# Self attention of a one-layer decoder: masked key copies ahead of masked query and value copies, and one division for two units from a PSUM stretch across two banks

## The edit

In the self layer ACT and DVE make the four masked key copies at step 0 and the two masked query copies at step 1 (before: queries at step 0, keys at step 1), and the copies made last carry the semaphore. ACT copies the values (`vh`) after the masked copies of step 1 in place of before them. In the self layer two units share one stretch of PSUM that begins 272 elements before the end of bank 4 and ends 272 elements into bank 5, and DVE divides both at once at every second step; there is one such stretch, so the first `values` of a pair waits for the division of the pair before. In cross attention the layout of PSUM and the order of the work stay as they are.

```diff
@@ -47,7 +47,8 @@
         self.wq, self.wk, self.wv, self.wo = w
         self.qclasses = 4 if cross else 2
 
-        self.class_slots = {1: (0, 1, 2, 3), 3: (4, 5), 4: (6, 7)} if cross else {0: (0, 1), 1: (4, 5, 6, 7)}
+        self.class_slots = {1: (0, 1, 2, 3), 3: (4, 5), 4: (6, 7)} if cross else {0: (4, 5, 6, 7), 1: (0, 1)}
+        self.last_classes = list(self.class_slots.values())[-1]
         self.masks = 8 if cross else 0
         self.qscale = IWS * float(np.float32(self.dk ** -0.5))
 
@@ -267,6 +268,11 @@
 
         first_tables = CHUNKS[1] + 2
 
+        def halves(la, pair, width):
+
+            start = 4 * 512 + pair % 2 * 512 if la.cross else 5 * 512 - HB * width
+            return psum[:, start:start + 2 * HB * width]
+
         def vsrc(la, b2_, jp):
             return M0[S * b2_:S * b2_ + S, :].rearrange("p (n j c d) -> p n j c d", j=2, c=2, d=la.dk)[:, :, jp]
 
@@ -625,13 +631,9 @@
                     n = g * la.nh + u
                     quad, half = us[u]
                     pe.wait_ge(s["ph"], n + 1)
-                    if not la.cross:
-                        wait(pe, s["nm"], n - 1)
-                        dst = PVB[u % 2]
-                    else:
-                        if u % 2 == 0:
-                            wait(pe, s["nm"], g * (la.nh // 2) + u // 2 - 1)
-                        dst = PVB[u // 2 % 2][:, u % 2 * HB * W:]
+                    if u % 2 == 0:
+                        wait(pe, s["nm"], g * (la.nh // 2) + u // 2 - (1 if la.cross else 0))
+                    dst = halves(la, u // 2, W)[:, u % 2 * HB * W:]
                     if early:
                         early()
                     if u == 0:
@@ -644,7 +646,7 @@
                     m.then_inc(s["pv"], 1)
 
                 def AT(g, i):
-                    pe.wait_ge(s["nm"], (g + 1) * (la.nh // 2 if la.cross else la.nh))
+                    pe.wait_ge(s["nm"], (g + 1) * (la.nh // 2))
                     pe.wait_ge(s["klo"], min(g + 3, G) if isinstance(g, int) else g + 3)
                     for t in range(GT):
                         m = nc.tensor.transpose(M1[:, t * P:(t + 1) * P], at[i][:, t, :], ident[:])
@@ -906,7 +908,7 @@
                         k = la.masks + c + (0 if src is qh else 4)
                         m = nc.scalar.activation(dst[:, :, c, :], src[:].rearrange("p (b s) -> p b s", b=GB), ACT.Copy,
                                                  scale=cst[:, k:k + 1])
-                    if part[-1] == 7:
+                    if part == la.last_classes:
                         m.then_inc(s["kz"], 1)
 
                 def vh(g, i):
@@ -954,8 +956,6 @@
                         if follow:
                             if u == slot(la, "QK"):
                                 qkh(g + 1, 1 - i)
-                            if u == slot(la, "V"):
-                                vh(g + 1, 1 - i)
                         if u == slot(la, "AT") and not first_group(g):
                             ah(g - 1)
                         if route and u == slot(la, "HIGH"):
@@ -969,20 +969,22 @@
                                 ch(g + 2, i)
                         if follow and u in la.class_slots:
                             classes(g + 1, 1 - i, la.class_slots[u])
+                        if follow and u == slot(la, "V"):
+                            vh(g + 1, 1 - i)
 
                 def opening(last_out):
 
-                    of_q, *of_k = la.class_slots.values()
+                    first_part, *parts_left = la.class_slots.values()
                     xh(0, 0)
                     if la.cross:
                         ch(0, 0)
                     qkh(0, 0)
-                    classes(0, 0, of_q)
+                    classes(0, 0, first_part)
                     if la.cross:
                         last_out()
                         vh(0, 0)
                         act.wait_ge(w_split, G)
-                    for part in of_k:
+                    for part in parts_left:
                         classes(0, 0, part)
                     if not la.cross:
                         vh(0, 0)
@@ -1118,15 +1120,15 @@
                 def norm(g, u, i):
 
                     quad, half = us[u]
-                    many = 2 * HB if la.cross else HB
+                    many = 2 * HB
                     dve.wait_ge(s["pv"], g * la.nh + u + 1)
-                    n = g * (la.nh // 2) + u // 2 if la.cross else g * la.nh + u
-                    k = (u // 2 if la.cross else u) % 2
-                    raw = PVB[k][:, 0:many * W]
+                    n = g * (la.nh // 2) + u // 2
+                    k = u // 2 % 2
+                    raw = halves(la, u // 2, W)
                     recip = rc[k][:, 0:many]
                     nc.vector.reciprocal(recip, raw.rearrange("p (b jc e) -> p b jc e", b=many, jc=4)[:, :, :, la.dk]).then_inc(s["rc"], 1)
                     dve.wait_ge(s["rc"], n + 1)
-                    ts = slice(0, GT) if la.cross else slice(half * 2, half * 2 + 2)
+                    ts = slice(0, GT)
                     for c in range(2):
                         for b2_ in range(2):
                             rows = slice(S * c, S * c + S)
@@ -1173,7 +1175,7 @@
                             if tables:
                                 whole(0, lead[1][:, GT * E:])
                             keep(g - 2, i, p - 1, lead[1])
-                        if not la.cross or u % 2 == 0:
+                        if u % 2 == 0:
                             if u > 0:
                                 norm(g, u - 1, i)
                             elif not first:
@@ -1212,17 +1214,17 @@
 
                 def opening(last):
 
-                    of_q, *of_k = la.class_slots.values()
+                    first_part, *parts_left = la.class_slots.values()
                     xl(0, 0)
                     if la.cross:
                         cl(0, 0)
                         last["norm"]()
                     qkl(0, 0)
-                    classes(0, 0, of_q)
+                    classes(0, 0, first_part)
                     if la.cross:
                         last["al"]()
                         dve.wait_ge(w_split, G)
-                    for n, part in enumerate(of_k):
+                    for n, part in enumerate(parts_left):
                         classes(0, 0, part)
                         if la.cross and n == 0:
                             last["stats"]()
```

## The program it belongs to

```python
def _L0_attn_ref(src, Wq, bq, Wk, bk, Wv, bv, Wo, bo):
    HEAD = 8
    BLOCK = 64
    ...
    q = (src @ Wq + bq).reshape(B, nb, bs, H, dk)
    k = (src @ Wk + bk).reshape(B, nb, bs, H, dk)
    v = (src @ Wv + bv).reshape(B, nb, bs, H, dk)
    scores = jnp.einsum('bnqhd,bnkhd->bhnqk', q, k) * dk ** (-0.5)
    probs = jax.nn.softmax(scores, axis=-1)
    out = jnp.einsum('bhnqk,bnkhd->bnqhd', probs, v).reshape(B, S, D)
    return out @ Wo + bo
...
x = _layernorm(x + _L0_attn_ref(x, ...), axis=-1)
x = _layernorm(x + _L0_xattn_ref(x, ctx_1024, ctx_1024, mask, ...), axis=-1)
x = _layernorm(x + _L0_ffn_ref(x, ...), axis=-1)
```

## Where the time went without the edit

| | |
|---|---|
| median of 3 runs | 1133.26 us (1129.27 to 1133.63) |
| the profiled execution | 1124.15 us, its span 1122.4 us |
| PE busy | 927.0 us (83%) |
| PE weight load busy | 825.1 us (74%) |
| DVE busy | 810.6 us (72%) |
| ACT busy | 710.5 us (63%) |
| POOL busy | 432.4 us (39%) |
| mean granted TensorE clock | 0.914 of full |

### Its profile

How to read it: one execution, slowest core, us unless ns; L and a number is a source line. 1 busy time by engine, 2 the same in 40 slices (tenths; PEclk the granted TensorE clock), 3 DMA queues, 4 the chain that set the end, 5 groups by cost and what they waited for, 6 DMA issues and landing times. The chain is left out here.

```text
span 1122.4 us, 30856 instructions
## 1 busy us (share of the span) xinstructions
PE 927.0 (83%) x11092; PEld 825.1 (74%) x11093; DVE 810.6 (72%) x2368; ACT 710.5 (63%) x1194; POOL 432.4 (39%) x527
## 2 busy tenths in 40 slices
PE   2888878788879998989898988786049999999991
PEld 1777767777758887878787876675049999999990
DVE  3688789787966888878887887556726766767771
ACT  3666676666658776767676665442027787777871
POOL 3123334242420111111111115434635767677673
PEclk9988899888969999999999998868569999999996
DMA  5960000000010000000010000000132232232210
GB/s 160 199 102 20 9 19 17 11 19 9 11 25 13 14 13 14 13 12 21 2 23 10 13 2 25 30 20 26 39 68 59 66 67 69 64 70 59 59 34 0
DMA packets 103725, 42.26 MB, mean 38 GB/s; under 512 B 58290, under 2 KB 99516, under 8 KB 103668
## 3 DMA queue, kind: packets, MB, share of 16 engines
q1 hardware_dynamic: 98676, 32.95, 14.6%
q0 software_dynamic: 4992, 8.54, 2.4%
HBM read 20.69 MB, written 16.57 MB: 33 GB/s over the span
## 5 line engine op out<-in xcount | busy, mean ns | idle before, releaser
L1116 DVE TENSOR_REDUCE mx<-psum 128x8 bf16<-128x512 f32 x192 | 132.4, 690 | 97.7 <-PE psum L533 74.6
L921 ACT ACTIVATE pr<-psum 128x512 f32<-128x512 f32 x192 | 114.1, 594 | 93.1 <-PE psum L612 85.6
L380 POOL TENSOR_SCALAR ve<-mv 128x4 f32<-128x4 f32 x55 | 16.6, 302 | 384.0 <-DVE mv L1274 369.3
L925 ACT ACTIVATE pt<-psum 128x512 f32<-128x512 f32 x192 | 113.4, 591 | 62.6 <-PE psum L621 59.8
L509 POOL DMA_INDIRECT out_dram<-X,dest x92 | 126.3, 1373 | 67.2 <-ACT X L1024 49.1
L621 PE MATMUL psum<-ident,pr 128*128 128x128 f32 x768 | 126.7, 291 | 18.1 <-ACT pr L921 16.4
L643 PE MATMUL psum<-vz_cross,pt 128*128 128x36 f32 x1024 | 132.1, 277 | 0.0
L643 PEld LDWEIGHTS psum<-vz_cross,pt 128*128 128x128 f32 x1024 | 130.7, 200 | 0.0
L1136 DVE TENSOR_TENSOR at<-psum,rc 64x64 f32<-64x64 f32 x512 | 113.8, 222 | 9.5
L621 PEld LDWEIGHTS psum<-ident,pr 128*128 128x128 f32 x768 | 92.4, 149 | 30.5 <-ACT pr L921 21.7
L612 PE MATMUL psum<-mx,negI 128*128 128x512 bf16 x192 | 77.3, 403 | 29.9 <-DVE mx L1116 28.6
(11 more groups left out here) (224 smaller groups left out, 3054.3 us busy)
## 6 DMA issues: line engine op xcount, KB each, us to landing
xd<-blank SPq DMA_DIRECT2D x1, 6072.0 KB, 38.3
X<-xd SPq DMA_DIRECT2D x23, 264.0 KB
X<-x_dram SPq DMA_DIRECT2D x16, 256.0 KB, 2.9
wst<-w_dram SPq DMA_DIRECT2D x16, 256.0 KB, 2.7
cin<-ctx_in_dram SPq DMA_DIRECT2D x16, 256.0 KB, 2.9
out_dram<-X,dest POOLq DMA_INDIRECT x92, 2.2
mraw<-mask_dram SPq DMA_DIRECT2D x32, 32.0 KB, 2.7
xd<-XTa,pos POOLq DMA_INDIRECT x64
```

The lines of the kernel that those rows point to most:

```text
L921: nc.scalar.activation(pr[u % 2][:], SC[u % 2][:], ACT.Exp).then_inc(s["ex"], 1)
L925: nc.scalar.activation(pt[u % 2][:], TB[u % 2][:], ACT.Copy).then_inc(s["ph"], 1)
L1116: nc.vector.tensor_reduce(mx[u % 2][:], SC[u % 2][:].rearrange("p (r k) -> p r k", k=S), AX.X, ALU.max).then_inc(s["mx"], 1)
```

## Timing with the edit

The edit saved 3.7% of the run time.

| | before | after |
|---|---|---|
| median of 10 runs | 1129.24 us (1122.79 to 1137.37) | 1088.16 us (1084.26 to 1092.07) |
| the profiled execution, its span | 1124.15 us, 1122.4 us | 1092.52 us, 1090.7 us |
| PE, DVE, ACT busy | 927.0, 810.6, 710.5 us | 920.9, 783.0, 710.0 us |
| mean granted TensorE clock | 0.914 | 0.921 |

The ratio after to before is 0.963, with a 95% interval from 0.9601 to 0.966. The forecast was 1118 us in a range from 1107 to 1129 us: right in direction and wrong in size, since a gain of 15 us was forecast and one of 41.1 us measured, 2.7 times as much.

A forecast was written before the change was run, and what follows sets the result against it. The prediction took PE and ACT to be late in turns in self attention. It summed 0.9 to 1.2 us in 16 groups to 14 to 19 us, less a little for clock: 15 us, to 1118 us, range 1107 to 1129 us.

The forecast's parts named there:

- the masked copies would end sooner: ACT, self attention: the last masked copy would end near 165.1 in place of 166.84 us, some 1.7 us sooner.
- PE would keep only part of this: Self attention at full clock: a transposition needs an exponential behind all copies, so only about 0.75 to 1 us per group.
- the divisions matter little: DVE, twice per group: eight instructions (1.8 us) become four (1.2 us); some 1.5 us freed per group, mostly off the path.
- the wait for the one PSUM stretch: Strongest slower way: PE waits for DVE over 1 us at both pairs, exponentials late; about 1142 us, slower given 0.06.
- a little that a busier PE may lose to a lower granted clock: Whole kernel: a small unsized loss taken off the 14 to 19 us, leaving a gain of 15 us.
- treated the low clock of the kernel before as given: Self attention where the clock is lower: PE is behind at this place anyway and keeps nearly the 1.7 us.
- 0.9 to 1.2 us per group: Self attention: the summed gain in each of 16 groups, 14 to 19 us over the kernel.
- The exponential of unit 2 came later: ACT, self attention: key copies replace query copies ahead of this exponential, so it comes about 1.2 us later.
- 0.2 us for sooner maxima: DVE, self attention: time freed by fewer divisions lets the maxima come sooner, for perhaps 0.2 us.
- 0.3 us for a wait for the division: Self attention: the first values of a group wait for the last division, a loss of about 0.3 us.
- putting keys ahead of queries leaves ACT's work before the semaphore the same: ACT, self attention: key copies trade places with query copies and ACT's sum of work stays the same.

## Review

### Why the size was wrong: half of the gain was the clock

**Main cause.** The kernel became 41 us faster (1129.24 to 1088.16 us) because PE no longer stands still for 2.5 us once per group of self attention, and this had cost twice. In fourteen of the 16 groups, 38.0 us shorter in the traces, about 20 us were path, and about 18 us were lost because the granted clock fell to half (1.2 GHz) about when the wait ended and PE did the next work at half speed. The second part is shown by a kernel that kept the late copies of before and only filled the wait with ten needless matmuls: it took 1105.4 us against 1128.86 us, and its granted clock in self attention was 1.00 in place of 0.91. Between the medians, 23.5 us go to the clock and the 17.2 us from there to the changed kernel to the path.

**What was right.** It was forecast that the masked copies would end sooner, by 1.7 us (they ended 2.08 us sooner after the copy of queries and keys that starts them: 5.92 in place of 8.00 us), that PE would keep only part of this since the exponential of unit 3 stands behind all of ACT's copies in either order, and that the divisions matter little. The trace after shows PE waiting 0.75 us for just this exponential. DVE's 128 elements took 289 ns where 290 ns was forecast. With each unit divided by itself again the changed kernel took 1090.69 us, 2.5 us more, and the wait for the one PSUM stretch, feared as the way to a slower kernel, summed to 1.2 us from 60 to 240 us.

**The step that failed: the clock.** The forecast was a sum of path per group, less a little for the clock. It took off "a little that a busier PE may lose to a lower granted clock". The sign was wrong. In self attention the granted clock rose from 0.91 to 1.00, while PE's busy share of fourteen groups rose from 84% (210.39 of 251.6 us) to 90% (192.91 of 213.6 us). The term was put at a small loss and was a gain of about 18 us. The forecast treated the low clock of the kernel before as given, and asked only how much of the 1.7 us by which the copies would come sooner a group would keep under it. But the low stretches came with the wait that the change removes: at 94 us, towards the end of a wait of 2.48 us, the clock went from 1.00 to 0.50 and stayed there for 6.8 us. The groups of before told it too: 16.8 us where the clock stayed up, and, but for the first of them, 17.7 to 19.3 us where it fell.

**The term that was too small: the path.** 0.9 to 1.2 us per group was forecast at full and low clock together, 1.5 us was measured at full clock (16.8 to 15.3 us). This matters much less than the clock: over the kernel 14 to 19 us of path were forecast, and 17.2 us (medians) or 19.8 us (fourteen groups) measured. Of the 1.5 us, 1.18 us came between the transpositions of units 1 and 3, where 0.75 to 1 us had been allowed: ACT comes to the exponential 0.49 us sooner, most of it from its own wait of 0.39 us ahead of the value copies, which is gone, and PE takes up the result 0.05 us after it ends in place of 0.74 us. The exponential of unit 2 came later, as forecast (by 1.23 us, 1.2 us was said), and PE waited 0.41 us for it, which the sum had no term for and which is already taken off these 1.18 us. The other 0.33 us came in the second half of the group, where the forecast took off 0.1 us, as 0.2 us for sooner maxima less 0.3 us for a wait for the division that hardly occurs (1.2 us in all from 60 to 240 us). The division of two units is the larger part of this: with each unit divided by itself a group takes 15.8 us in place of 15.3 us, since PE then waits up to 0.9 us for DVE's query copies.

**A reason that was wrong on the way.** It was held that putting keys ahead of queries leaves ACT's work before the semaphore the same and so doesn't change when the masked copies end, apart from the move of the value copies. With this order alone undone the changed kernel took 1107.62 us, 19 us more. There ACT waits 0.94 us for PE before the copy of the transposed output; work placed ahead of that wait is free, and work placed behind it is late. With the value copies alone put back it took 1114.35 us, 26 us more. The two losses together are more than the whole gain, since either one is enough to bring back a wait of 1.7 us and with it most of the dips of the clock.

### What to carry to other kernels

Where PE waits once per loop, price the wait twice: by its length, and by what the granted clock does in the microseconds behind it. Put loop periods with and without a dip side by side (16.8 and 19.2 us here) before you treat a low clock as given; a few needless matmuls in the gap tell cheaply what it costs. In an in-order queue, put the long work ahead of the instruction that has to wait for another engine anyway, and the work that nobody is waiting for behind all the rest.

### What the runs showed of the hardware that was not expected

- Waits of 1.7 to 2.9 us on PE, once in some 17 us, came with stretches at 1.2 GHz of 3.4 us (three of them, in the kernel before, of 6.8 us) that began between 1.0 us before and 1.5 us after the end of the wait. A dip of 3.4 us cost 1.4 to 1.6 us in the kernel with the value copies put back (17.3 to 17.5 against 15.9 us), and a dip of 6.8 us 2.4 us in the kernel before (19.2 against 16.8 us). In the changed kernel, whose longest waits there are 0.8 us, the clock stayed at 1.00 for the whole of the steady part of self attention.
- The same wait doesn't always bring a dip: three groups in a row of the kernel before kept 1.00 through waits of 2.5 us, as did one group in four with the value copies put back. With the queries put first again, two waits of 1.7 us passed without a dip before they began to come in every group. What tells these groups apart stays open, and so does whether the length of the wait counts or PE's share of busy time.
- Ten needless matmuls per group on an engine that was 84% busy in this stage made the kernel 23.5 us faster.
